# First x tiles in order on one queue, the first turned tile ahead of the third tile's statistics, other padding between the turns

**Profile.** One profiled execution on the slowest core, in us unless ns is written; L12 is line 12 of the kernel. 1 busy time (PEld: TensorE's weight loads), 2 busy tenths in 40 slices (PEclk: granted clock), 3 DMA queues, 4 the chain that ended last, 5 costly groups with the idle time before them and its releaser, 6 DMA issues.

```text
span 524.7 us, 8017 instructions; the slowest of 8 cores (522.3 to 524.7 us)
## 1 busy us (share of the span) xinstructions
PE 513.2 (98%) x2549; PEld 245.6 (47%) x2549; DVE 269.0 (51%) x366; ACT 180.6 (34%) x273; POOL 194.3 (37%) x293
## 2 busy tenths in 40 slices
PE   5999999999999999999999999999999999999997
PEld 5844464444444444444444444444444444444443
DVE  3545753554436554684355767658644743641023
ACT  1412421322124613323514424263624624721311
POOL 2833322344331222231212343384255435435431
PEclk9899999999999999999999999999999999999999
DMA  7999525546875664552317469777335035012012
GB/s 166 156 182 206 116 60 101 118 75 137 164 148 105 160 181 130 132 163 78 143 59 195 68 112 199 135 147 170 60 126 197 1 122 174 27 80 81 2 57 104
DMA packets 46697, 63.45 MB, mean 121 GB/s; under 512 B 27968, under 2 KB 28224, under 8 KB 46656
## 3 DMA queue, kind: packets, MB, share of 16 engines
q1 hardware_dynamic: 35712, 43.00, 26.4%
q0 software_dynamic: 10368, 18.88, 23.9%
q10 hardware_dynamic: 576, 1.06, 0.8%
HBM read 60.83 MB, written 14.68 MB: 144 GB/s over the span
## 4 chain that ended last, share of the span: by engine, by line
PE 87%; DMA 7%; POOL 3%; issue 1%; DVE 1%; ACT 0%; DVEq 0%; POOLq 0%; ACTq 0%
PE pp L229 45%; PE pp L285 21%; PE pp L261 11%; PE pp L275 11%; DMA wA<-w_attn 6%; POOL wA L574 2%; DMA xin<-x 1%; DVE xhatT L348 1%; POOL rstd L567 0%; POOL nmr L569 0%; PE pp L212 0%; DVE rs L451 0%; POOL vt L565 0%; DVE x L453 0%; ACT aa L491 0%
## 5 line engine op out<-in xcount | busy, mean ns | idle before, releaser
L229 PE MATMUL pp<-xhatT,wA 128*128 128x512 bf16 (+1 forms) x1328 | 278.2, 371 | 1.7 <-DMA wA<-w_attn 0.9
L229 PEld LDWEIGHTS pp<-xhatT,wA 128*128 128x128 bf16 x1328 | 129.6, 98 | 148.2 <-issue 2.8
L615 POOL TENSOR_TENSOR y<-kk,sg 128x512 bf16<-128x512 f32 x32 | 42.8, 1339 | 101.9 <-DVE kk L382 101.9
L285 PE MATMUL pp<-wF_v,ksq 128*128 128x512 bf16 (+1 forms) x264 | 58.0, 373 | 0.0
L285 PE MATMUL pp<-wF_r,xr 128*128 128x512 bf16 x256 | 58.0, 379 | 0.0
L261 PE MATMUL pp<-wo,y 128*128 128x512 bf16 x256 | 55.9, 379 | 0.0
L275 PE MATMUL pp<-xk,wF_k 128*128 128x512 bf16 x256 | 55.9, 379 | 0.0
L413 DVE TENSOR_TENSOR rs<-pp,rs 128x512 f32<-128x512 f32 x30 | 20.5, 690 | 68.7 <-PE pp L285 68.7
L362 DVE TENSOR_TENSOR kk<-pp,kk 128x512 f32<-128x512 f32 x32 | 22.0, 689 | 56.7 <-PE pp L229 30.5
L645 POOL TENSOR_TENSOR xf<-xf,rs 128x512 f32<-128x512 f32 x24 | 31.3, 1309 | 51.2 <-DVE rs L413 51.2
L497 ACT ACTIVATE sg<-pp 128x512 f32<-128x512 f32 x32 | 19.1, 597 | 83.5 <-PE pp L229 83.5
(11 more groups left out here) (39 smaller groups left out, 350.5 us busy)
## 6 DMA issues: line engine op xcount, KB each, us to landing
wA<-w_attn POOLq DMA_DIRECT2D x40, 256.0 KB, 7.0
x<-x SPq DMA_DIRECT2D x16, 512.0 KB, 4.2
out<-x SPq DMA_DIRECT2D x15, 512.0 KB, 3.0
xin<-x SPq DMA_DIRECT2D x14, 512.0 KB, 4.7
xf<-out SPq DMA_DIRECT2D x12, 512.0 KB, 4.4
out<-xf SPq DMA_DIRECT2D x12, 512.0 KB, 2.9
wo<-w_out POOLq DMA_DIRECT2D x8, 256.0 KB, 5.7
wF_k<-w_ffn POOLq DMA_DIRECT2D x8, 256.0 KB, 5.8
```

The costliest lines, as they stand in the source:

```text
L229: ins = pe.matmul(bank(name, b, c)[:, lo:hi], wA[:, c, m, kc * 128:(kc + 1) * 128], xhatT[:, b % 2, kc, lo:hi], start=(kc == 0), stop=(kc ...
L285: ins = pe.matmul(bank(name, b, i)[:, :hi - lo], src[:, kc, t * 128:(t + 1) * 128], w[:, kc * D + lo: kc * D + hi], start=(kc == 0), stop= ...
L615: po.tensor_tensor(y2[:, y2_slot(b, c), :], kk[:, u % 2, :], sg[:, u % 2, :], OP.mult).then_inc(y2_done, 1)
```

**Starting point.**

| | us |
|---|---|
| median of 3 runs (lowest, highest) | 525.85 (525.34, 526.46) |
| the profiled execution's own time | 526.27 |
| its span on the slowest core (core 1) | 524.7 |
| spans of the eight cores | 522.3 to 524.7 |
| TensorE busy with matmuls | 513.2 |
| VectorE, GpSimd, ScalarE busy | 269.0, 194.3, 180.6 |
| granted TensorE clock from 0 to 10 us, 10 to 20 us, 20 to 50 us | 1.00, 0.83, 1.00 |

**Reference program.**

```python
def layer(x):                                    # x: (8, 2048, 1024) f32
    n = rmsnorm(layernorm(x)) * gamma
    q, k, v, g = n @ wq, n @ wk, n @ wv, n @ wg
    a = sigmoid(n @ wa)
    y = q * scan(a, k * v) * silu(g)             # y_t = a_t * y_(t-1) + (k*v)_t
    x = x + y @ wo
    h = layernorm(x)
    prev = h shifted by one token
    hr, hk = mu_r * h + (1 - mu_r) * prev, mu_k * h + (1 - mu_k) * prev
    return x + sigmoid(hr @ W_r) * (relu(hk @ W_k) ** 2 @ W_v)
```

**Change tried.** Before, tiles 0 and 2 of the first block are loaded by SyncE's queue and tiles 1 and 3 by ScalarE's; now all four are loaded by SyncE's, in order, and ScalarE's has only gamma and mu. VectorE takes the first turned tile between the statistics of tiles 1 and 2. GpSimd no longer waits for tile 0 to land before its first weights but works the first root ahead of them, and the other roots and weights take turns in another order. The idle products go from 85, 15, 15 and 10 to 85, 45 and 30, and the third turn moves from ahead of the first unit into it.

```diff
--- before.py
+++ after.py
@@ -236,8 +236,8 @@
 
             for m in range(3):
                 columns(b, 0, m, 0, 256)
-                if m < 2 - (b == 0):
-                    turn(b, m + 2 + (b == 0))
+                if m < 2:
+                    turn(b, m + 2)
             for m in range(3):
                 columns(b, 0, m, 256, L)
             for m in range(3, 5):
@@ -308,11 +308,9 @@
         pe.wait_ge(ident_p, 2)
         idle_products(85)
         turn(0, 0)
-        idle_products(15)
+        idle_products(45)
         turn(0, 1)
-        idle_products(15)
-        turn(0, 2)
-        idle_products(10)
+        idle_products(30)
         for b, c in UNITS:
             if c == 0 and b < 2:
                 first_unit(b)
@@ -329,15 +327,13 @@
     def vector_program():
         ve = nc.vector
 
-        def statistics(w, b, t, src, halves=(0, 1)):
-            for h in halves:
+        def statistics(w, b, t, src):
+            for h in range(2):
                 if w == 1:
                     ve.wait_ge(xin_in[t], 16 * (b + 1))
                 else:
                     wait_free(ve, "o", b, 2 * t + h)
                 ve.bn_stats(bst[w][:, t, 6 * h:6 * h + 6], src[:, t, h * 512:(h + 1) * 512]).then_inc(part[w], 1)
-            if 1 not in halves:
-                return
             ve.wait_ge(part[w], 2 * (NT * b + t + 1))
             ve.bn_aggr(mv[w][:, t, :], bst[w][:, t, :]).then_inc(agg[w], 1)
 
@@ -413,9 +409,12 @@
             ve.tensor_tensor(rs[:, i % 4, :], bank("w", b, i)[:, :], rs[:, i % 4, :], OP.mult).then_inc(free_of("w", b, i), 1)
 
         ve.memset(xh2T[:, :, PAD - 1:PAD], 0.0).then_inc(ready_v, 1)
-        for t in range(NT):
-            statistics(1, 0, t, xin)
-        for t in range(NT):
+        statistics(1, 0, 0, xin)
+        statistics(1, 0, 1, xin)
+        turned_tile(0, 0)
+        statistics(1, 0, 2, xin)
+        statistics(1, 0, 3, xin)
+        for t in range(1, NT):
             turned_tile(0, t)
         ve.wait_ge(mu_in, 16)
         ve.tensor_scalar(om[:, :], mu[:, :], -1.0, 1.0, OP.mult, OP.add).then_inc(ready_v, 1)
@@ -510,8 +509,6 @@
                 pm[:, j % 4, :], xh2T[:, c, PAD - 1 + b * L: PAD - 1 + (b + 1) * L], AF.Copy,
                 scale=om[:, j:j + 1]).then_inc(mix_s, 1)
 
-        for t in (1, 3):
-            ac.dma_start(xin[:, t, :], x_d[t * 128:(t + 1) * 128, :]).then_inc(xin_in[t], 16)
         ac.dma_start(gam[:, :], gam_d[:, :]).then_inc(gam_in, 16)
         ac.dma_start(mu[:, :], mu_d[:, :]).then_inc(mu_in, 16)
         ac.preload_act_table_set("sigmoid_and_others")
@@ -588,15 +585,14 @@
             ident[:, :], ident[:, :], pattern=[[1, 128]], compare_op=OP.is_equal, fill=0.0, base=0,
             channel_multiplier=-1).then_inc(ident_p, 1)
         po.wait_ge(ready_p, 1)
-        po.wait_ge(xin_in[0], 16)
+        root(1, 0, 0)
         load_weights(0, 0)
         load_weights(0, 1)
+        root(1, 0, 1)
         load_weights(0, 2)
-        root(1, 0, 0)
-        root(1, 0, 1)
         load_weights(0, 3)
+        root(1, 0, 2)
         load_weights(0, 4)
-        root(1, 0, 2)
         root(1, 0, 3)
         for c in range(1, FIRST):
             for m in range(5):
@@ -699,8 +695,8 @@
             sp.wait_ge(applied[1], NT * (b - 1) + t + 1)
             load_x(b, t)
 
-        load_x(0, 0)
-        load_x(0, 2)
+        for t in range(NT):
+            load_x(0, t)
         for t, (c, m) in enumerate(((1, 4), (2, 2), (3, 0), (3, 3))):
             sp.wait_ge(w_in[c, m], 16)
             next_x(1, t)
```

**Predicted.** TensorE was taken as the bound, with weights second; the smaller of 0.3 + 0.3 + 0.9 and 1.0 to 1.5 us gave about 1.1 us gain, so 524.8 us, 8 in 10 between 523.6 and 526.2.

**Effect.** The edit hardly moved the run time (+0.18%).

The changed kernel takes 526.88 us (median of 21 runs) against 525.77 us before (21 runs): a ratio of 1.0018, 95% interval 1.0012 to 1.0024, so about 1 us slower. The profiled execution took 526.07 us, the quickest of the changed kernel's 21, and that of before 526.27 us, above the median of its kernel. So the two profiles side by side hide most of the difference, and what follows leans on several cores and several kernels.

What follows compares the result with a forecast made beforehand.

Steps and rivals of the forecast that it cites:

- TensorE bounds the kernel, and what is won at the start carries to the end: Whole kernel: 513 of its 524.7 us are matmul; about 1.1 us gained at the start carries to the end.
- Tile 0 lands 3 us earlier: First x tile: alone in front, it lands at 5.5 to 6 us, 3 us earlier; first turn at about 10.3 us.
- The padding sets the pace, first projection at 18.5 us: Before the first projection: 45 and 30 products take 4.1 and 2.7 us; it starts near 18.5 us, 0.9 us earlier.
- The third turn inside the first unit costs 0.65 us, and 0.3 us come back from VectorE's waits: First unit: the moved turn leaves 0.3 us of the 0.9 us earlier start; VectorE's waits give another 0.3 us.
- The weights come 1.0 to 1.5 us earlier, as gaps in the transfers close: Transfers from 6 to 13 us: gaps total 1.8 us; issuing the first weights earlier recovers 1.0 to 1.5 us.
- The risk named for slower: Tile 0 lands only at 8 us, 35 added products stand on the path, first projection 20.8 us, time about 527.0 us.
- gain of 1.1 us: Whole kernel: the smaller of 0.3 + 0.3 + 0.9 and the weights' 1.0 to 1.5 us, about 1.1 us.

**Why the prediction was wrong.**

It forecast 524.8 us, and the kernel took 526.88 us against 525.77 us before.

**Main cause.** Loading the first four x tiles by a single queue brings tile 0 earlier, but not the four together, and what is left of the gain goes into VectorE's new order and into weights that are as late as they were. Take the late core of each pair of neighbours (the one whose first tile comes second), mean of four cores. The statistics of tile 0 start at 6.42 us instead of 8.73 us, 2.3 us earlier. VectorE then waits for tile 1, whose statistics start at 9.57 us instead of 10.25 us, and the last x tile lands at 12.1 us against 11.9 us. The fourth turned tile, which the second halves of the first projections need, is done at 21.72 us instead of 21.99 us, 0.3 us earlier. Behind that point 0.7 to 0.9 us are lost to late weights, before and after. With VectorE's order alone put back (all statistics ahead of the turned tiles) the kernel took 525.73 us, with GpSimd's alone (three weights ahead of the first root) 525.76 us: ratios of 0.9993 and 0.9995 to a kernel before of 526.0 us beside them, where the changed kernel stood at 1.0018 to its own. So with either of the two old orders no loss is left. With both x queues back it took 529.03 us (1.0055), so the queue was a gain, of some 2 us, in which a lower clock from 14 to 20 us (0.60 to 0.78 on the late cores, against 1.00) may have a part.

**TensorE bounds the kernel, and what is won at the start carries to the end: right.** From the turn of the second block's first tiles to the end it is 464.0 us in both kernels.

**Tile 0 lands 3 us earlier: the size was off, and it was taken for the whole front.** The estimate, from bytes moved, looked at one core. The cores go in pairs, in which one gets its tile first: it starts tile 0 at 4.5 us, its neighbour at 5.9 to 7.0 us. The slowest core sets the time, so tile 0 is 2.3 us earlier in this profile. From landing to first turn the forecast had 4.6 us, and it took 4.6 us (6.98 to 11.57 us on core 1). But the landings of tiles 1 to 3 were put at nothing: on these cores tile 1's statistics start only 0.7 us earlier, and 1.6 of the 2.3 us end there. The gain is smaller still elsewhere: in two more traces of the changed kernel, on another chip, the late cores start tile 0 at 6.78 us on average (6.45 to 7.21). The Trainium skill, page "HBM Reference", section "Specifications (TRN2)", states that the two cores of a domain share its bandwidth. The trace fits that, but shows no equal shares in the first microseconds: from 2 to 4 us core 0 moved 0.61 MB and core 1 0.35 MB.

**The padding sets the pace, first projection at 18.5 us: wrong.** An idle product (the padding that TensorE does until there is a tile to turn) was priced at 0.091 us at full clock, but that is the mean of 85, of which the first ones ran at about half the pace of the later ones (105 against 57 ns from start to start in the changed kernel). The 45 took 2.68 us (0.060 us each) and not 4.1 us, and the first projection started at 17.77 us, 0.95 us after the padding had ended, when the second turned tile was ready.

**The third turn inside the first unit costs 0.65 us, and 0.3 us come back from VectorE's waits: this is the step that failed first.** The prediction put at nothing what VectorE's own new order costs. VectorE idled 1.35 us for the first turned tile while tile 2's statistics stood ready behind it. The fourth tile's statistics began at 14.93 instead of 13.48 us, its turned tile was done at 22.16 instead of 22.24 us, and of a start that was 1.7 us earlier 0.2 us were left at the second halves of the first unit (22.30 us, against 20.75 + 2 x 0.87 = 22.49 us). Nothing came back: TensorE has 1.6 us of new waits for turned tiles. With VectorE's old order the fourth turned tile was done 0.5 us earlier on the mean of the late cores (21.18 against 21.72 us).

**The weights come 1.0 to 1.5 us earlier, as gaps in the transfers close: wrong in mechanism and size.** The forecast took the earlier x tile to mean earlier weights. In the new order the first weights wait for the first root, 3.3 us behind tile 0's statistics instead of 0.5 us, so they go out later (10.33 us against 9.51 us on core 1), and the last twenty wait for the fourth root, behind VectorE's held statistics (18.84 us against 18.42 us). The gaps stayed: the transfer engines' share from 10 to 14 us went from 0.77 to 0.67 on core 1. The weight that ended TensorE's wait near 57 us came 0.2 us earlier there, first row before, second after:

```profile
57.22 3.61 PE L229 MATMUL pp<-xhatT,wA 128*128 128x512 bf16 x16 [0.86 <-DMA wA<-w_attn]
```

```profile
57.03 3.62 PE L229 MATMUL pp<-xhatT,wA 128*128 128x512 bf16 x16 [0.15 <-DMA wA<-w_attn]
```

With GpSimd's old order the share was 1.03 to 1.08 on the late cores, TensorE waited for no weight on three of the four, and the stretch from the fourth turned tile to the second block's turn shrank from 38.35 to 37.52 us. On another chip, where TensorE's clock was 0.92 to 0.95 from 20 to 56 us, neither of two profiles of the changed kernel has a wait for weights, and it took 0.9998 and 0.9994 of the time before. That fits a loss by late weights, but doesn't show it, as the clock differs too.

**The risk named for slower** was that tile 0 would land only at 8 us and the added products would stand on the path. It did not happen: tile 0's statistics started at 5.9 to 7.0 us on the late cores. With TensorE's old program and its shorter padding the kernel took 527.26 us, no better, and TensorE's granted clock from 14 to 20 us was 0.50 to 0.56 on three of the four late cores, where it is 1.00 in the changed kernel.

**What stays open.** The traces show why there was no gain of 1.1 us, but not all of the loss of 1 us. In the two profiles the late cores of the changed kernel reach the second block's turn 0.4 us earlier than before, yet over 20 runs the late core of a pair averages 524.6 us, against 523.9 us with GpSimd's order back and 523.9 us for the kernel before beside it. If tile 0 comes as late in ordinary executions as in the two traces from the other chip (6.78 us against 6.42 us), that is an estimated 0.4 us of it. The rest is in no trace, as the execution profiled was the quickest of its kernel. The changed kernel was also never measured beside the versions with one order put back. Whether the two orders' costs add up is open too: on the chip with the lower clock, where nothing waits for weights, both put back gained nothing (530.55 against 530.45 us, and 531.17 against 530.64 us). GpSimd's new order alone in the kernel before cost 0.26% there, without a wait for weights: the first projection started 11.3 to 12.2 us behind tile 0's statistics on the late cores, against 10.4 us in the profile of before.

**What to carry to other kernels.**

When the front of a pipeline is sped up, follow the last tile to its consumer and not only the first. Transfers put in order bring the first one earlier and the last one no earlier, and an in-order engine that takes tile 0's late step ahead of tile 2's early one holds up everything behind it. Look at where the issue of other transfers stands in the same instruction stream, because a transfer behind a root waits for all that the root waits for. With several cores, price a step on the late core of each pair, and take several executions before believing two single profiles that differ by less than the cores do.

**What was not expected of the hardware.**

Two neighbouring cores are served unequally when each has one queue in order: tile 0 at 4.45 to 4.56 us on one, 5.91 to 6.98 us on the other, in all four pairs. With two queues the profile of before has 7.20 to 7.31 us and 8.47 to 8.99 us.

The granted clock is recorded as 1.00 from the first microsecond, but the first products are slow. On core 1 of the changed kernel these are the granted clock (third number from the end) from 2 to 4 us, the idle products up to 6 us, and the 45 later ones (durations in ns, first and last start in us):

```profile
2.00:4.00 2.00, 2.00 (x21) 2.00 (x20) 0.00 (x0) 1.27 (x1) 0.00 (x0) 1.00 0.75 177
```

```profile
L206 PE MATMUL pp<-ident x40: 266/311/311, 1.9 to 6.0; 128*128 128x128 bf16 x40
```

```profile
L206 PE MATMUL pp<-ident x45: 219/219/219, 12.0 to 14.5; 128*128 128x128 bf16 x45
```

The first 40 start about 105 ns apart (4.1 us for 39 steps), the 45 about 57 ns apart (2.5 us for 44). The Trainium skill, page "TensorE: Matmul & The Clock Gate", section "Wait — 56ns, not 53.3ns?", gives 106.7 ns from start to start for 128 columns at 1.2 GHz and 55.6 ns at 2.4 GHz. The trace agrees with both figures: the first products go at the pace of the lower level, and the recorded clock alone would have misled here.
